# A routed expert layer on one Trainium2 core: the last two experts' results added by one-hot products, and a batch of rows split in two halves

## The chip, the core and the metric

The kernel runs on one core of one Trainium2 chip. The core has five engines with an instruction stream each: TensorE (PE, matrix products, results in PSUM), VectorE (DVE), ScalarE (ACT), GpSimd (POOL) and SyncE (SP, which here only issues DMAs). They meet through semaphores. The metric is the device time of one execution in microseconds (us), lower is better. A percentage is counted from the median before, 152.21 us.

## The reference, cut to what matters

There are 2 batches of 512 tokens with 128 features. A cross-attention over 154 context rows is added to `x`; then comes a layer of 8 experts, of which each token uses two.

```python
x = x + tanh(g_xattn) * xattn(layernorm(x), ctx)          # 16 heads
xt = layernorm(x)                                         # 1024 tokens, 128 features
topv, topi = top_k(softmax(xt @ Wr), 2); topv /= sum(topv)
keep = cumsum(onehot(topi), axis=0) <= 160                # 160 places for each expert and choice
h = gelu(xt @ W1[e] + b1[e]); y = h @ W2[e] + b2[e]       # 128 -> 512 -> 128, for each expert e
x = x + tanh(g_ffn) * sum(topv * keep * y)                # at most two y for each token
```

## The kernel before, in words

Each engine has its own function; their order is written out by hand, one instruction after the other. Attention and router come first and are not touched. Then the tokens are brought to their experts, in two batches of four tiles of 128 tokens (`blocks`).

**Rows out.** ACT's `normalised(1)` (L663) makes the normalised rows of the second batch, tile by tile; `high_of_rows(1)` (L670) rounds them to fp32r in one instruction, and DVE's `low_of_rows(1)` (L1308) takes what the rounding lost. A product in full precision is then three (or, where one side is exact, two) fp32r products of such high and low parts. POOL's `send` (L530) scatters the rows into a table `slots` in device memory by indirect DMA, two for each tile, 16 in all. When all have landed SP loads every expert's 320 rows back (L369, tile `xs`, three tiles of 128 places, the last one 64 long), with the token's number in column 128. Experts 0 and 1 do not wait for that: `gather_on_chip` (PE, L1029) picks their rows by one-hot products from `rows_part`, first half from batch 0, second from batch 1.

**Experts.** For each expert PE runs `gather` (L1055, transposes into `turn`), `up` (L1070), `down` (L1084) and `turn_results` (L1094, transposes back, into PSUM banks `sc1` and `av`). ACT does `high_rows` (L685), `hidden` (L704, GELU) and `add_bias` (L692). DVE does `low_rows` (L1434), `split_hidden` (L1456 and L1457, twice each), `low_weights` (L1465, L1466) and `results_out` (L1443), which multiplies by the place's weight into `y`, one of two buffers (profile name `p`). In turn e of DVE's last loop stand `low_rows(e+1)`, `results_out(e-2)`, `split_hidden(e)`; the last two `results_out` come behind the loop.

**Results back.** POOL sends each expert's three tiles of `y` by indirect DMA to a table `results` in device memory (L557, 24 sends). Experts 0 to 5 share two tables, one for each choice; experts 6 and 7 have a table each, so that four tables of 512 KB are cleared beforehand (L344). `results_out(e)` waits until the sends of expert e-2 have landed, since `y` has two buffers. SP reads the two choice tables when the sends of experts 0 to 5 have landed (L374), the table of expert 6 when that has landed (L377), that of expert 7 in four pieces at the end (L381). DVE adds all four to `X` (L1495 twice, L1497, L1502 in four pieces), and SP stores each piece (L384).

Of the kernel before, what the change touches and what calls it, by code (L numbers as in the profile page):

```python
# [26 lines left out]
F32 = mybir.dt.float32  # L27
# [23 lines left out]
ST = -(-SLOTS // P)  # L51
OWN_TABLE = (E - 2, E - 1)
TABLES = TOPK + len(OWN_TABLE)
PLACES = (E * SLOTS // P + 1) * P
# [21 lines left out]
def build(nc, x, ctxT, gx, gf, wqT, wkT, wvT, woT, wr, w1, b1T, w2, b2T, out):  # L76
    with ExitStack() as stack:
# [9 lines left out]
        slots = nc.dram_tensor("slots", (PLACES, ROW), F32, kind="Internal").ap()  # L87
        results = nc.dram_tensor("results", (TABLES * T, D), F32, kind="Internal").ap()

# [120 lines left out]
        choice_rows = xn_all[:, :].rearrange("p (k n d) -> p k n d", k=TOPK, n=NT)  # L210
        own_rows = p0_all[:, 0:2 * NT * D].rearrange("p (w n d) -> p w n d", w=2, n=NT)
        fin = X

        def gathered(e):
# [59 lines left out]
        back = [sem(f"back{n}") for n in range(2)]  # L274
        back_own = [sem(f"back_own{e}") for e in OWN_TABLE]
        padded, weights_ready, index_ready = sem("padded"), sem("weights_ready"), sem("index_ready")
        choice_in = [sem(f"choice_in{k}") for k in range(TOPK)]
        own_in, last_in = sem("own_in"), [sem(f"last_in{n}") for n in range(4)]
# [4 lines left out]
        res_d = results.rearrange("(g p n) d -> p g n d", g=TABLES, p=P)  # L283

# [3 lines left out]

        blocks = ((0, QT), (QT, NT))

        BESIDE = [(5, 0, 0), (6, 0, 2)]
# [38 lines left out]
        def _(sp):  # L330
# [58 lines left out]
        def _(pool):  # L389
# [108 lines left out]
            step(pool.memset(chosen_first[0:CAP - P, 1:2], 1.0))  # L498
            pool.memset(table_row[:, 0:OWN_TABLE[0], 0:1], 0.0)
            step(pool.memset(table_row[:, 0:OWN_TABLE[0], 1:ST], float(T)))  # L500
            step(pool.memset(table_row[0:CAP - P, 0:OWN_TABLE[0], 1:2], 0.0))
            for g, e in enumerate(OWN_TABLE):
                pool.memset(table_row[:, e, :], float((TOPK + g) * T))
            pool.iota(rows[:, :, D], pattern=[[1, NT]], base=0, channel_multiplier=NT,
# [37 lines left out]

            pool.wait_ge(laid, 16 * (1 + TABLES))
            pool.wait_ge(consts3, 2)
# [5 lines left out]

            for e in range(E):
                pool.wait_ge(index_ready, 1 if e <= ON_CHIP else 2)
                pool.wait_ge(y_ready, e + 1)
                landed = back_own[OWN_TABLE.index(e)] if e in OWN_TABLE else back[e % 2]
                for n in range(ST):
                    m = P if n < ST - 1 else LAST
                    nc.gpsimd.indirect_dma_start(  # L557
                        out=results, out_offset=bass.IndirectOffsetOnAxis(ap=result_of[0:m, e, n:n + 1], axis=0),
                        in_=y[0:m, e % 2, n, :], in_offset=None,
                        bounds_check=TABLES * T - 1, oob_is_err=False).then_inc(landed, 16)  # L560


        @block.scalar
        def _(act):
# [93 lines left out]

            def normalised(k):

                act.wait_ge(shift_ready, 1)
                for t in range(*blocks[k]):
# [3 lines left out]
            def high_of_rows(k):  # L666

                tiles = slice(*blocks[k])
                act.wait_ge(rows_ready, 1 + k * QT)
                act.activation(rows_part[:, 0, tiles, :], rows[:, tiles, 0:D], ACT.Copy).then_inc(rows_high, 1)  # L670

            high_of_rows(0)
# [4 lines left out]
            normalised(1)  # L677
            high_of_rows(1)

# [33 lines left out]
            for e in range(ON_CHIP, E):  # L713
# [3 lines left out]
                if e > ON_CHIP:  # L717
                    add_bias(e - 1)
            add_bias(E - 1)


        @block.tensor
        def _(pe):
# [295 lines left out]
            def gather_on_chip(e, k):  # L1019

                ps = gathered(e)
                pe.wait_ge(rows_split, k + 1)
                pe.wait_ge(sel_ready, 1 if k == 0 else e + 2)
                if k == 0:
                    pe.wait_ge(sc_free, 3 * NG)
                    pe.wait_ge(oT_ready, NG // 2)
                for t in range(*blocks[k]):
                    for part in range(2):
                        mm = pe.matmul(ps, rows_part[:, part, t, :], sel(e, t), start=(t == part == 0),  # L1029
                                       stop=(t == NT - 1 and part == 1), skip_group_check=True)  # L1030
                if k:
                    mm.then_inc(xsT_ps, 1)
# [87 lines left out]
        def _(dve):  # L1120
# [182 lines left out]

            def low_of_rows(k):

                tiles = slice(*blocks[k])
                dve.wait_ge(rows_high, k + 1)
                dve.tensor_tensor(rows_part[:, 1, tiles, :], rows[:, tiles, 0:D], rows_part[:, 0, tiles, :],  # L1308
                                  ALU.subtract).then_inc(rows_split, 1)
# [93 lines left out]
            copy_turned(attnT, 1)  # L1403
            low_of_rows(0)
            choose_and_add(1)
# [6 lines left out]
            select_rows(1, slice(0, 1))  # L1412
            low_of_rows(1)

# [22 lines left out]
            def results_out(e):  # L1437

                dve.wait_ge(y_ps, e + 1)
                dve.wait_ge(weights_ready, 1 if e <= ON_CHIP else 2)  # L1440
                if e >= 2:
                    dve.wait_ge(back[e % 2], 16 * ST * (e // 2))
                dve.tensor_tensor(y[:, e % 2, :, :], (sc1, av)[e % 2][:, 0:ST * D]  # L1443
                                  .rearrange("p (n d) -> p n d", d=D),
# [17 lines left out]
            def low_weights(e):  # L1462
# [18 lines left out]
            for e in range(ON_CHIP, E):  # L1481
# [55 lines left out]
```

## Time and profile before

| | before |
|---|---|
| median of 3 runs | 152.21 us (151.7 to 153.53) |
| profiled execution, its own time | 152.24 us |
| its span, first to last instruction | 150.5 us, 2102 instructions |
| PE / DVE / ACT / POOL busy | 112.4 / 100.1 / 67.9 / 86.3 us |
| mean granted TensorE clock | 0.943 of 2.4 GHz |

The span is the profiled execution seen by the instructions; its own time is 1.74 us longer. In the rows below times are microseconds from the span's start. A row of the timeline reads: start, length, engine, line, operation, output<-input, shapes, count; in brackets the idle time before it and what ended that. Several instructions of one line that follow each other are merged, and then the length is that of the group. A DMA_INDIRECT row of POOL is the time in which it writes the descriptors of one send; the data land later.

### The profile page before, as it was taken

How to read it: one execution, taken by the hardware profiler on the slowest of the kernel's cores; microseconds unless marked ns; L12 is line 12 of the kernel's file. 1: busy time of each engine (PE TensorE's matmuls, PEld its weight loads, DVE VectorE, ACT ScalarE, POOL GpSimd, SP SyncE). 2: the span in 40 equal slices, each digit the busy share in tenths (PEclk: the TensorE clock that was granted, in tenths of full speed). 3: DMA queues.
4: the chain of work that ended last, by engine and by line, in shares of the span. 5: the costliest groups of instructions: out<-in, count | busy, mean ns of one | idle time of the engine just before them, and what ended most of it. 6: DMA issues, size and time to landing. Idle time of an engine off the chain costs nothing.

```text
span 150.5 us, 2102 instructions
## 1 busy us (share of the span) xinstructions
PE 112.4 (75%) x644; PEld 78.3 (52%) x644; DVE 100.1 (66%) x269; ACT 67.9 (45%) x120; POOL 86.3 (57%) x133
## 2 busy tenths in 40 slices
PE   0339999899899998989959866987999999710000
PEld 0124765455455555774239436875899899600000
DVE  4695756857665655665947948795999997612342
ACT  5822476166270754145537585434865466100000
POOL 6589689999937101012577567800771678777500
PEclk9999999999999999969999999999999999996555
DMA  4999850013850000000299101138300011128445
GB/s 119 258 194 266 214 144 0 0 28 118 264 154 0 0 0 4 0 0 2 67 252 346 43 18 54 50 74 206 89 18 20 16 40 41 38 48 303 154 122 159
DMA packets 21722, 14.77 MB, mean 98 GB/s; under 512 B 3176, under 2 KB 19767, under 8 KB 21712
## 3 DMA queue, kind: packets, MB, share of 16 engines
q1 hardware_dynamic: 20144, 12.41, 31.0%
q0 software_dynamic: 1280, 2.10, 4.2%
q10 hardware_dynamic: 288, 0.13, 0.3%
q8 instruction: 5, 0.08, 0.2%
q14 instruction: 5, 0.04, 0.1%
HBM read 8.50 MB, written 6.43 MB: 99 GB/s over the span
## 4 chain that ended last, share of the span: by engine, by line
PE 36%; DVE 20%; issue 13%; DMA 10%; POOL 10%; ACT 4%; SPq 3%; POOLq 1%; DVEq 0%; ACTq 0%
PE turn L788 7%; POOL results L557 6%; PE av L844 5%; DVE top L1163 4%; PE turn L801 4%; POOL slots L530 3%; PE av L852 3%; DMA X<-x 3%; PE turn L807 2%; DMA results<-p,result_of 2%; PE sc L749 2%; DMA parts_all<-slots 2%; DVE shared L1457 2%; PE sc L820 2%; DMA p_all<-results 2%
## 5 line engine op out<-in xcount | busy, mean ns | idle before, releaser
L1163 DVE TENSOR_REDUCE top<-turn 128x3 fp32r<-128x462 f32 (+2 forms) x44 | 26.2, 606 | 14.7 <-PE turn L788 7.4
L557 POOL DMA_INDIRECT results<-p,result_of x24 | 25.3, 1054 | 18.4 <-DVE p L1443 12.0
L648 ACT ACTIVATE p_all<-sc 128x1024 f32<-128x1024 f32 x16 | 15.5, 1022 | 15.7 <-PE sc L820 15.6
L788 PE MATMUL turn<-shared,q_all 128*128 128x462 f32 (+2 forms) x44 | 21.1, 485 | 1.4 <-DVE top L1163 0.6
L530 POOL DMA_INDIRECT slots<-rows,slot_of x16 | 16.6, 1040 | 6.9 <-issue 5.1
L1070 PE MATMUL sc<-q_all,w_all 128*128 128x320 f32 x96 | 17.0, 319 | 1.5 <-issue 1.5
L521 POOL TENSOR_SCALAR_AFFINE_SELECT p_all<-p_all 128x512 f32<-128x512 f32 x8 | 5.1, 638 | 21.4 <-ACT p_all L648 21.4
L704 ACT ACTIVATE late<-sc,B 128x320 f32<-128x320 f32 x32 | 14.8, 528 | 5.3 <-PE sc L1070 5.3
L1070 PEld LDWEIGHTS sc<-q_all,w_all 128*128 128x128 f32 x96 | 14.2, 188 | 2.2 <-issue 1.9
L788 PEld LDWEIGHTS turn<-shared,q_all 128*128 128x128 f32 x44 | 8.8, 200 | 10.2 <-ACT q_pack_all L614 4.7
L1457 DVE TENSOR_TENSOR shared<-late,shared 128x640 fp32r<-128x640 f32 x16 | 13.2, 826 | 0.6
L844 PE MATMUL av<-p_all,late 128*32 128x512 f32 x64 | 8.9, 632 | 0.1
L1456 DVE CAST shared<-late 128x640 fp32r<-128x640 f32 x16 | 8.1, 505 | 0.6 <-ACT late L704 0.6
L614 ACT ACTIVATE q_pack_all<-turn 128x512 fp32r<-128x512 f32 x8 | 4.8, 600 | 5.1 <-PE turn L807 5.1
L449 POOL TENSOR_TENSOR shared<-kT_part,head_mask 128x1540 fp32r<-128x1540 f32 (+1 forms) x2 | 7.1, 3534 | 0.0
L801 PE MATMUL turn<-q_all,pack_q 128*128 128x512 f32 x16 | 6.6, 496 | 0.5
L427 POOL TENSOR_TENSOR rstd<-mean_var,half 128x4 f32<-128x4 f32 x4 | 4.2, 1039 | 4.6 <-DVE mean_var L1149 4.5
L852 PE MATMUL av<-p,late 128*128 128x384 f32 x16 | 6.8, 505 | 0.0
L743 PE MATMUL sc<-CT,WK 128*128 128x320 f32 x2 | 1.4, 820 | 5.9 <-DMA CT<-ctxT 5.9
L807 PEld LDWEIGHTS turn<-identr,top 128*128 128x128 f32 x32 | 5.2, 207 | 1.1 <-DVE top L1163 0.3
L632 ACT ACTIVATE late<-av 128x512 f32<-128x512 f32 x4 | 2.4, 597 | 7.2 <-PE av L852 7.2
L692 ACT ACTIVATE yT<-av,B 128x320 f32<-128x320 f32 x4 | 2.1, 529 | 7.2 <-PE av L1084 7.2
(205 smaller groups left out, 250.9 us busy)
## 6 DMA issues: line engine op xcount, KB each, us to landing
results<-zeros SPq DMA_DIRECT2D x4, 512.0 KB, 6.7
W<-w SPq DMA_DIRECT2D x8, 256.0 KB, 3.2
p_all<-w SPq DMA_DIRECT2D x8, 256.0 KB, 5.2
slots<-slot SPq DMA_DIRECT2D x1, 1386.0 KB, 10.6
parts_all<-slots SPq DMA_DIRECT2D x6, 198.0 KB, 3.7
xn_all<-results SPq DMA_DIRECT2D x2, 512.0 KB, 4.3
X<-x SPq DMA_DIRECT2D x2, 256.0 KB, 3.7
p_all<-results SPq DMA_DIRECT2D x1, 512.0 KB, 3.6
```

The source lines that it names most:

```text
L530: nc.gpsimd.indirect_dma_start(out=slots, out_offset=bass.IndirectOffsetOnAxis(ap=slot_of[:, c:c + 1], axis=0), in_=rows[:, t, :], in_offs ...
L557: nc.gpsimd.indirect_dma_start(out=results, out_offset=bass.IndirectOffsetOnAxis(ap=result_of[0:m, e, n:n + 1], axis=0), in_=y[0:m, e % 2, ...
L648: act.activation(p0[:, t, heads, :], sc[:, heads, :], ACT.Exp, scale=SCALE).then_inc(sc_free, 1)
L704: act.activation(hT[:, e % 2, c, :], sc[:, c, 0:SLOTS], ACT.Gelu, bias=B1[:, e, c:c + 1]).then_inc(h_ready, 1)
L788: mm = pe.matmul(o, qT[:, 0, b, qt * P:qt * P + P], kTr[:, b, h0:h0 + nh, 0:keys], start=True, stop=(qt >= 2), skip_group_check=True)
L801: pe.matmul(ps, pack_q[:, part, i].rearrange("p j s d -> p (j s d)"), qT[:, part, b, :], start=(part == 0), stop=False, skip_group_check=True)
L807: mm = pe.matmul(ps[:, t * P:t * P + P], top[:, t, 4 * i:4 * i + 4, :].rearrange("p j s -> p (j s)"), identr[:, :], start=False, stop=True ...
L844: pe.matmul(av[32 * j:32 * j + VW, :], v0[:, b].rearrange("p h d -> p (h d)")[:, at:at + VW], p0[:, g % 2, j, :], start=(g % 2 == 0), stop ...
L852: pe.matmul(av[:, P:S], v1[:, b].rearrange("p i j d -> p (i j d)")[:, at:at + 4 * VW], p1[:, g % 2, :], start=False, stop=True, skip_group ...
L1070: mm = pe.matmul(sc[:, c, 0:SLOTS], w1_part[:, e, wp, c * P:c * P + P], xsT[:, e % 2, xp, :], start=(wp == xp == 0), stop=(wp == 1))
L1163: dve.tensor_reduce(top[:, qt, h0:h0 + nh, 3 * HD], ps[:, 0:nh * keys].rearrange("p (h k) -> p h k", h=nh), AX.X, ALU.max).then_inc(turn_f ...
L1457: dve.tensor_tensor(hT_part[:, t, 1, c:c + 2, 0:SLOTS], h, hT_part[:, t, 0, c:c + 2, 0:SLOTS], ALU.subtract).then_inc(h_split, 1)
```

## The change

Two things are changed.

The results of experts 6 and 7 no longer go through device memory. DVE's `mark_tokens` compares the row of all 1024 token numbers (`token_row`, made once by POOL) with the token number of each place: a 128 x 1024 one-hot tile, three for each expert, written over weights that are no longer needed. DVE's `split_results` splits the weighted results into high and low fp32r parts. PE's `pick_results` multiplies these by the one-hots, summing both experts into the two `turn` banks (features x 512 tokens each): 24 products of 512 columns. ACT copies each bank to SBUF (`sumT`), PE turns it by four transposes (`turn_sums`), and DVE adds it to `X` from PSUM, in four pieces as before. With it go six sends of POOL, two table clears, the reads of L377 and L381 and the add of L1497, and `results_out` of experts 6 and 7 writes to a place of its own (`y_last`) and waits for no landing.

And ACT normalises and rounds the second batch in two pairs of tiles (`HALVES`), DVE splits each pair, and the second part of `gather_on_chip` waits for a pair, not for all four tiles.

```diff
-OWN_TABLE = (E - 2, E - 1)
-TABLES = TOPK + len(OWN_TABLE)
+STORED = E - 2
...
+        token_row = W1[:, :, :].rearrange("p n f -> p (n f)")
+        y_last = W2[:, :, :, :].rearrange("p n c d -> p (n c d)")[:, 0:2 * ST * D].rearrange(
+            "p (e n d) -> p e n d", e=2, n=ST)
+        sumT = late[:, 0:2 * QT * P].rearrange("p (h q) -> p h q", h=2)
+        def pick(e, n):
+            return w1_all[:, 2 * F * n:2 * F * n + T] if e == STORED else w2_low[:, n].rearrange("p w c d -> p (w c d)")
...
+        HALVES = ((QT, QT + 2), (QT + 2, NT))
...
                 if e == SPLIT_FIRST:
-                    for g in range(TOPK, TABLES):
-                        clear_table(g)
...
             for n in range(2):
-                sp.wait_ge(back[n], 16 * ST * (E - len(OWN_TABLE)) // 2)
+                sp.wait_ge(back[n], 16 * ST * STORED // 2)
             for k in range(TOPK):
                 sp.dma_start(choice_rows[:, k], res_d[:, k]).then_inc(choice_in[k], 16)
-            sp.wait_ge(w_late_split, E - SPLIT_FIRST)
-            sp.wait_ge(back_own[0], 16 * ST)
-            sp.dma_start(own_rows[:, 0], res_d[:, TOPK]).then_inc(own_in, 16)
-            sp.wait_ge(back_own[1], 16 * ST)
             n = NT // NPIECES
-            for c in range(NPIECES):
-                sp.dma_start(own_rows[:, 1, n * c:n * c + n], res_d[:, TOPK + 1, n * c:n * c + n]).then_inc(last_in[c], 16)
...
-            pool.wait_ge(laid, 16 * (1 + TABLES))
+            pool.wait_ge(laid, 16 * (1 + TOPK))
...                                           # behind the 16 sends of rows:
+            pool.iota(token_row, pattern=[[1, NT], [NT, P]], base=0, channel_multiplier=0,
+                      allow_small_or_imprecise_dtypes=True).then_inc(token_ready, 1)
-            for e in range(E):
+            for e in range(STORED):
...                                           # ACT
+            for pair in HALVES:
+                normalised(pair)
+                high_of_rows(*pair)
...
             add_bias(E - 1)
+            for h in range(2):
+                act.wait_ge(sum_ps, h + 1)
+                act.activation(sumT[:, h, :], turn[h][:, :], ACT.Copy).then_inc(sum_copied, 1)
...                                           # PE, gather_on_chip
-                pe.wait_ge(rows_split, k + 1)
+                if k == 0:
+                    pe.wait_ge(rows_split, 1)
...
                 for t in range(*blocks[k]):
+                    if k:
+                        pe.wait_ge(rows_split, 2 + (t - QT) // 2)
...
+            def pick_results(e, h):
+                pe.wait_ge(y_split, e - STORED + 1)
+                for n in range(ST):
+                    m = P if n < ST - 1 else LAST
+                    pe.wait_ge(pick_ready, ST * (e - STORED) + n + 1)
+                    for part in range(2):
+                        mm = pe.matmul(turn[h][:, :], y_part[e - STORED][0:m, part, n, :],
+                                       pick(e, n)[0:m, h * QT * P:(h + 1) * QT * P],
+                                       start=(e == STORED and n == part == 0),
+                                       stop=(e == E - 1 and n == ST - 1 and part == 1), skip_group_check=True)
+                if e == E - 1:
+                    mm.then_inc(sum_ps, 1)
+            def turn_sums(h):
+                pe.wait_ge(h_ready, FC * E)
+                pe.wait_ge(sum_copied, h + 1)
+                for n in range(QT):
+                    mm = pe.transpose(sc[:, h, n * P:n * P + P], sumT[:, h, n * P:n * P + P], identf[:, :])
+                mm.then_inc(sum_turned, 1)
             turn_results(E - 2)
             down(E - 1)
             turn_results(E - 1)
+            for e in range(STORED, E):
+                for h in range(2):
+                    pick_results(e, h)
+            for h in range(2):
+                turn_sums(h)
...                                           # DVE, results_out
-                if e >= 2:
+                if 2 <= e < STORED:
                     dve.wait_ge(back[e % 2], 16 * ST * (e // 2))
...
+            PICKS = {4: [(E - 2, 0)], 5: [(E - 2, 1), (E - 2, 2)], 6: [(E - 1, 0)]}
+            def mark_tokens(e, n):
+                m = P if n < ST - 1 else LAST
+                dve.wait_ge(token_ready, 1)
+                dve.tensor_scalar(pick(e, n)[0:m, :], token_row[0:m, :], xs[0:m, e, n, D:D + 1], None,
+                                  ALU.is_equal).then_inc(pick_ready, 1)
+            def split_results(e):
+                i = e - STORED
+                dve.wait_ge(y_ready, e + 1)
+                step(dve.tensor_copy(y_part[i][:, 0], y_last[:, i]))
+                dve.tensor_tensor(y_part[i][:, 1], y_last[:, i], y_part[i][:, 0], ALU.subtract).then_inc(y_split, 1)
...
                 split_hidden(e)
...
+                for tile in PICKS.get(e, ()):
+                    mark_tokens(*tile)
             results_out(E - 2)
+            split_results(E - 2)
+            mark_tokens(E - 1, 1)
+            mark_tokens(E - 1, 2)
             results_out(E - 1)
+            split_results(E - 1)
             for k in range(TOPK):
                 dve.wait_ge(choice_in[k], 16)
                 step(dve.tensor_tensor(fin[:, :, :], fin[:, :, :], choice_rows[:, k], ALU.add))
-            dve.wait_ge(own_in, 16)
-            step(dve.tensor_tensor(fin[:, :, :], fin[:, :, :], own_rows[:, 0], ALU.add))
...
-                dve.wait_ge(last_in[c], 16)
-                dve.tensor_tensor(fin[:, tiles, :], fin[:, tiles, :], own_rows[:, 1, tiles], ALU.add).then_inc(fin_ready, 1)
+                h, at = divmod(n * c, QT)
+                dve.wait_ge(sum_turned, h + 1)
+                dve.tensor_tensor(fin[:, tiles, :], fin[:, tiles, :], sc[:, h, at * P:(at + n) * P].rearrange(
+                    "p (n d) -> p n d", n=n), ALU.add).then_inc(fin_ready, 1)
```

## Rows read from the trace of the kernel before

**Rows 1.** Chain of waits, last part: start, us, what.

```profile
138.41 1.86 POOL results L557
140.57 3.18 DMA results<-p,result_of
```

**Rows 2.** Timeline of POOL: first send of results, then the 18 of experts 2 to 7.

```profile
105.74 1.07 POOL L557 DMA_INDIRECT results<-p,result_of  x1 [7.87 <-DVE p L1443]
...
117.33 1.27 POOL L557 DMA_INDIRECT results<-p,result_of  x1 [3.78 <-DVE p L1443]
...
125.63 1.02 POOL L557 DMA_INDIRECT results<-p,result_of  x1 [0.30 <-issue]
...
132.13 0.91 POOL L557 DMA_INDIRECT results<-p,result_of  x1 [0.30 <-issue]
...
140.57 0.94 POOL L557 DMA_INDIRECT results<-p,result_of  x1 [0.30 <-issue]
```

**Rows 3.** Timeline of all engines, from the choice tables' read to the stores.

```profile
134.33 0.82 SPq L374 DMA_DIRECT2D xn_all<-results  x2
138.19 2.53 DVE L1495 TENSOR_TENSOR X<-X,xn_all 128x1024 f32<-128x1024 f32 x2 [3.25 <-DMA xn_all<-results]
143.50 1.23 DVE L1497 TENSOR_TENSOR X<-X,p_all 128x1024 f32<-128x1024 f32 x1 [2.78 <-DMA p_all<-results]
146.13 0.76 DVE L1502 TENSOR_TENSOR X<-X,p_all 128x256 f32<-128x256 f32 x2 [1.40 <-DMA p_all<-results]
146.59 2.06 SPq L384 DMA_DIRECT2D out<-X  x4
```

**Rows 4.** Timeline, DVE in the last experts.

```profile
115.95 0.55 DVE L1443 TENSOR_TENSOR p<-sc,slot_weight 128x384 f32<-128x384 f32 x1
...
122.33 0.48 DVE L1434 TENSOR_TENSOR q_all<-turn,q_all 128x320 fp32r<-128x320 f32 x1
122.73 0.55 DVE L1443 TENSOR_TENSOR p<-sc,slot_weight 128x384 f32<-128x384 f32 x1
124.98 0.83 DVE L1457 TENSOR_TENSOR shared<-late,shared 128x640 fp32r<-128x640 f32 x1
126.62 0.56 DVE L1443 TENSOR_TENSOR p<-av,slot_weight 128x384 f32<-128x384 f32 x1 [0.81 <-DMA results<-p,result_of]
128.88 0.83 DVE L1457 TENSOR_TENSOR shared<-late,shared 128x640 fp32r<-128x640 f32 x1
```

**Rows 5.** Timeline, PE in the last experts.

```profile
124.55 1.49 PE L1070 MATMUL sc<-q_all,w_all 128*128 128x320 f32 x9
126.64 1.92 PE L1084 MATMUL sc<-shared,q_pack_all 128*128 128x320 f32 x12
132.10 0.55 PE L1094 MATMUL av<-identf,yT 128*128 128x128 f32 x3 [0.62 <-ACT yT L692]
```

**Rows 6.** Single lines: duration ns min/median/max, first and last start.

```profile
L1299 DVE TENSOR_SCALAR shared<-place_no,slot_f x16: 283/297/369, 85.6 to 92.9; 128x160 fp32r<-128x160 f32 x16
L1299 DVE TENSOR_SCALAR parts_all<-place_no,slot_f x8: 377/378/540, 72.8 to 75.0; 128x320 fp32r<-128x320 f32 x8
```

**Rows 7.** Group of instructions by shape: busy us, mean ns; idle before.

```profile
L584 ACT ACTIVATE q_all<-sc 128x512 fp32r<-128x512 f32 x2 | 1.2, 598 | 2.2 <-PE sc L749 2.2
```

**Rows 8.** Stretches: us, PE busy (count), granted clock, DMA share, GB/s.

```profile
64.00:65.00 1.00, 0.51 (x4) 1.00 0.00 0
66.00:67.00 1.00, 1.00 (x5) 0.50 0.00 0
88.00:89.00 1.00, 0.05 (x1) 1.00 0.19 68
136.00:137.00 1.00, 0.00 (x0) 0.87 0.90 307
```

**Rows 9.** Timeline, the second batch's rows and the loads behind them.

```profile
88.95 1.44 PE L1029 MATMUL sc<-shared,top 128*128 128x320 f32 x8 [1.28 <-DVE top L1308]
99.22 4.10 SPq L369 DMA_DIRECT2D parts_all<-slots  x8
```

More of the change, by code:

```diff
@@ L87, in build @@
         slots = nc.dram_tensor("slots", (PLACES, ROW), F32, kind="Internal").ap()
-        results = nc.dram_tensor("results", (TABLES * T, D), F32, kind="Internal").ap()
+        results = nc.dram_tensor("results", (TOPK * T, D), F32, kind="Internal").ap()
         X = sb("X", [P, NT, D])
@@ L210, in build @@
         choice_rows = xn_all[:, :].rearrange("p (k n d) -> p k n d", k=TOPK, n=NT)
-        own_rows = p0_all[:, 0:2 * NT * D].rearrange("p (w n d) -> p w n d", w=2, n=NT)
+        token_row = W1[:, :, :].rearrange("p n f -> p (n f)")
+        y_last = W2[:, :, :, :].rearrange("p n c d -> p (n c d)")[:, 0:2 * ST * D].rearrange(
+            "p (e n d) -> p e n d", e=2, n=ST)
+        sumT = late[:, 0:2 * QT * P].rearrange("p (h q) -> p h q", h=2)
         fin = X
+        def pick(e, n):
+            return w1_all[:, 2 * F * n:2 * F * n + T] if e == STORED else w2_low[:, n].rearrange("p w c d -> p (w c d)")
+        y_part = [pick(e, ST)[:, 0:2 * ST * D].rearrange("p (w n d) -> p w n d", w=2, n=ST)
+                  for e in range(STORED, E)]
         def gathered(e):
@@ L274, in build @@
         back = [sem(f"back{n}") for n in range(2)]
-        back_own = [sem(f"back_own{e}") for e in OWN_TABLE]
+        token_ready, pick_ready, y_split = sem("token_ready"), sem("pick_ready"), sem("y_split")
+        sum_ps, sum_copied, sum_turned = sem("sum_ps"), sem("sum_copied"), sem("sum_turned")
         padded, weights_ready, index_ready = sem("padded"), sem("weights_ready"), sem("index_ready")
         choice_in = [sem(f"choice_in{k}") for k in range(TOPK)]
-        own_in, last_in = sem("own_in"), [sem(f"last_in{n}") for n in range(4)]
         fin_ready, stored = sem("fin_ready"), sem("stored")
@@ L282, in build @@
         out_d = out.rearrange("(n p) d -> p n d", p=P)
-        res_d = results.rearrange("(g p n) d -> p g n d", g=TABLES, p=P)
+        res_d = results.rearrange("(g p n) d -> p g n d", g=TOPK, p=P)
         NPIECES = 4
         blocks = ((0, QT), (QT, NT))
+        HALVES = ((QT, QT + 2), (QT + 2, NT))
         BESIDE = [(5, 0, 0), (6, 0, 2)]
@@ L498, in _ @@
             step(pool.memset(chosen_first[0:CAP - P, 1:2], 1.0))
[L499 to L503, printed above, removed]
+            pool.memset(table_row[:, :, 0:1], 0.0)
+            step(pool.memset(table_row[:, :, 1:ST], float(T)))
+            step(pool.memset(table_row[0:CAP - P, :, 1:2], 0.0))
             pool.iota(rows[:, :, D], pattern=[[1, NT]], base=0, channel_multiplier=NT,
@@ L549, in _ @@
                 send(1, t)
-            for e in range(E):
+            pool.iota(token_row, pattern=[[1, NT], [NT, P]], base=0, channel_multiplier=0,
+                      allow_small_or_imprecise_dtypes=True).then_inc(token_ready, 1)
+            for e in range(STORED):
                 pool.wait_ge(index_ready, 1 if e <= ON_CHIP else 2)
                 pool.wait_ge(y_ready, e + 1)
-                landed = back_own[OWN_TABLE.index(e)] if e in OWN_TABLE else back[e % 2]
                 for n in range(ST):
@@ L559, in _ @@
                         in_=y[0:m, e % 2, n, :], in_offset=None,
-                        bounds_check=TABLES * T - 1, oob_is_err=False).then_inc(landed, 16)
+                        bounds_check=TOPK * T - 1, oob_is_err=False).then_inc(back[e % 2], 16)
         @block.scalar
@@ L657, in _, with normalised, high_of_rows @@
                     exp_of_difference(0)
-            def normalised(k):
+            def normalised(tiles):
                 act.wait_ge(shift_ready, 1)
-                for t in range(*blocks[k]):
+                for t in range(*tiles):
                     act.activation(rows[:, t, 0:D], x1[:, t, :], ACT.Identity, bias=shift[:, t:t + 1],
                                    scale=rstd[:, t:t + 1]).then_inc(rows_ready, 1)
-            def high_of_rows(k):
-                tiles = slice(*blocks[k])
-                act.wait_ge(rows_ready, 1 + k * QT)
+            def high_of_rows(t0, t1):
+                tiles = slice(t0, t1)
+                act.wait_ge(rows_ready, 1 + max(0, t1 - QT))
                 act.activation(rows_part[:, 0, tiles, :], rows[:, tiles, 0:D], ACT.Copy).then_inc(rows_high, 1)
-            high_of_rows(0)
+            high_of_rows(*blocks[0])
             copy_values(NG // 2 - 1)
@@ L1302, in select_rows, with low_of_rows @@
                 last.then_inc(sel_ready, 1)
-            def low_of_rows(k):
-                tiles = slice(*blocks[k])
-                dve.wait_ge(rows_high, k + 1)
+            def low_of_rows(n, t0, t1):
+                tiles = slice(t0, t1)
+                dve.wait_ge(rows_high, n + 1)
                 dve.tensor_tensor(rows_part[:, 1, tiles, :], rows[:, tiles, 0:D], rows_part[:, 0, tiles, :],
@@ L1403, in _ @@
             copy_turned(attnT, 1)
[L1404 removed]
+            low_of_rows(0, *blocks[0])
             choose_and_add(1)
@@ L1412, in _ @@
             select_rows(1, slice(0, 1))
-            low_of_rows(1)
+            for n, pair in enumerate(HALVES):
+                low_of_rows(1 + n, *pair)
             def results_and_weights(batch):
@@ L1440, in results_out @@
                 dve.wait_ge(weights_ready, 1 if e <= ON_CHIP else 2)
-                if e >= 2:
+                if 2 <= e < STORED:
                     dve.wait_ge(back[e % 2], 16 * ST * (e // 2))
-                dve.tensor_tensor(y[:, e % 2, :, :], (sc1, av)[e % 2][:, 0:ST * D]
+                dve.tensor_tensor(y[:, e % 2, :, :] if e < STORED else y_last[:, e - STORED], (sc1, av)[e % 2][:, 0:ST * D]
                                   .rearrange("p (n d) -> p n d", d=D),
```

2 lines of the change are left out of this document (removed).

## The prediction

> **What bounds the kernel now.** I read the chain of waits first, from its end: the last link is a DMA of POOL's last send of results [rows 1], so the end is set by the way through device memory. Then POOL's timeline. The sends of experts 2 to 7 stand back to back from 117.33 to 140.57, about 1.30 us each where only the issue stands between them (five steps from 125.63 to 132.13 take 6.50), though PE's last result is there at 132.65 [rows 2, 5]. So in this stretch POOL, not PE, sets the pace, and each expert sent costs 3.9 us. Third, what comes behind. The read of the two choice tables is issued at 134.33, when the sends of expert 5 have landed, 1.29 us behind the end of the one at 132.13 (0.91 long). DVE gets them at 138.19 and has both added at 140.72. Then it waits 2.78 us for the table of expert 6, adds it, waits again for that of expert 7, and only at 146.13 starts the four last adds; the last of four stores follows and the span ends at 150.5 [rows 2, 3]. The reader is to see that between 140.72 and 146.13 nothing happens but what experts 6 and 7 need.
>
> **The change, part by part.** The sum goes against the profiled execution, 152.24 us, 1.74 above its span and level with the median of 152.21.
>
> Removed: the last six sends, two table reads and one add of 1.23 us. If nothing else moved, the four adds would start at 140.72 instead of 146.13.
>
> Added ahead of that, on DVE: four one-hot comparisons within the experts' loop, one in turn 4, two in turn 5, one in turn 6. None of 128 x 1024 is in the trace. The same kind at 160 and 320 columns takes 297 and 378 ns [rows 6], 0.51 ns for a column more: 0.73 us at 1024 as an estimate. The upper bound is an add of that size, 1.27 us (2.53 for two) [rows 3]; the lower is 0.38, no dearer than 320 columns. I take 0.73, as the two rows are the same operation with the same kinds of operands. Successive DVE instructions overlap by some 0.07 (122.33 + 0.48 reaches past 122.73) [rows 4], so 0.67 each in a full queue.
>
> Who waits for that: `results_out(4)` ends at 123.28 now and has three comparisons ahead of it, so 125.29. A send starts some 0.83 us behind its result where POOL is free (expert 2's result is there at 115.95 + 0.55, its first send at 117.33 [rows 2, 4]). So expert 4 can be sent at 126.12 instead of 125.63: **0.5 us later**. `results_out(5)` ends at 125.81 + 4 x 0.67 + 0.55 = 129.04, ready for 129.87; POOL comes to it at 126.12 + 3.9 = 130.0, so no more is lost. PE loses little: `up(7)` started at 124.55 and its rows now come at about 122.73 + 2.0 = 124.7 [rows 4, 5].
>
> The read of the choice tables follows the last send of expert 5, so it also moves by 0.5, and DVE has both added at **141.2**. From there four adds of 0.38 (two in 0.76) [rows 3]; from PSUM I take the same. Now they need wait for no table, which closes a hole between the second and third; the stores then go at SP's pace, 2.06 us for four. That is worth 0.25.
>
> Added on the other way, PE's, which must be done by 141.2. `split_hidden(7)` ended at 129.71 (128.88 + 0.83) and stood 2.5 us behind `results_out(5)`, so it ends at 131.55; then half of `down(7)` (1.0), ACT's bias (0.62) and the turn (0.55) [rows 5] give the last result at 133.8, 1.1 later than now. On DVE meanwhile: results of expert 6 (0.5), their split (0.41 and 0.55), two comparisons (1.35), results and split of expert 7 (1.45), done at 135.8. PE's 24 products of 512 columns: 12 of 320 took 1.92 us [rows 5], so 0.256 each at 512 and 6.1 in all; the bound below is one column a cycle at 2.4 GHz, 5.1, above it the lower clock level (a rival). They run from 133.8 to 139.9; the first 12 need only expert 6, so DVE's 135.8 is in time for the rest. Then ACT's copy of the second bank (0.60) [rows 7], with 0.3 for the product's tail, and four transposes (0.65, from three in 0.55): the second half of the sums stands at **141.5**, the first at 140.6. DVE asks for them at 141.2 + 0.76 = 142.0 and at 141.2. So PE's work is hidden with half a microsecond to spare; what is late next is PE, and any delay over that shows in the end.
>
> POOL's new `iota` comes behind the row sends, where POOL idles 7.87 us before the first result [rows 2]; even several us there would be covered. The table clears are long past when the tail begins, and nothing of the tail waits for them: nothing.
>
> The pairs of rows: PE waited 1.28 us for the split of the rows at 88.95. With pairs it may start up to that much earlier. The loads of the other experts' rows are issued at 99.22 [rows 9], when POOL's sixteenth row send has landed, and POOL's first send still waits for the first tile only. The rounding now put between tiles delays the third tile by at most the 0.6 us of a 512-column copy [rows 7], while POOL has four sends (5 us) to do first. So I take nothing; the ends are a gain of 1.28 and no loss, since all of it runs under POOL's sends.
>
> **The sum**: 152.24 - (146.13 - 141.2) - 0.25 = **147.1 us**, 3.4% less.
>
> A rule speaks against this. The rows first: a send beside DVE's busy loop takes 1.02 at 125.63 against 0.94 for the last one, but one that began under DVE's large add took 1.86 [rows 1, 2]. So DVE can hold up descriptors by 0.9 us, and usually does by 0.1.
> The Trainium skill, page "SBUF — State Buffer", section "SBUF: two separate sides", has it that VectorE in its two-port mode and GpSimd lock each other out of a shared port for a whole instruction, so that GpSimd can't write descriptors meanwhile; by that each comparison would stop the sends for its length, the sum would be 149.5, and the 1.02 us of the send beside DVE's busy loop bears it out only in small part.
>
> **Rivals.**
> (A) As forecast, 147.1. Its own range is 145.3 to 148.6: below by the 0.5 of send delay and the 1.28 of the pairs; above by a PE that is 1.5 late. Chance 0.63.
> (B) The comparisons stop the sends. Four of 0.73, all ahead of expert 5's last send, are 2.9 instead of 0.5 on the choice tables: 149.5. For it the send of 1.86, against it the sends beside DVE's casts. Chance 0.10. (It is the mechanism that the page above names.)
> (C) The comparisons run at the add's rate, 1.2 in the queue. `results_out(4)` ends at 126.9, `results_out(5)` at 131.2, and expert 5's sends begin at 132.0 instead of 129.53 (125.63 and three steps): 2.5 later, so 149.1. Against it the slope of rows 6. Chance 0.05.
> (D) TensorE's clock falls during the products. It fell to 0.50 from 65 on behind thin work (0.51 busy at 64), and again at 136 to 137, after PE's last work at 132.65; it did not fall where PE stood nearly still for one us at 88 [rows 8]. The new PE tail has gaps of about 0.6 us between short pieces. At 1.2 GHz the 24 products cost 10.3, the transposes twice as much: second half at 146.1, two adds 0.76, then 2.46 to the end as now, and 1.74: 151.1. Chance 0.13.
> (E) The other side: the clock falls already at `up(7)`, since DVE's comparisons starve PE from 124.7 on. `up(7)` with its turn then takes 4.1, `down(6)` and `down(7)` 3.2 each, their turns with the bias 1.5 each, so the last result comes at 138.2; products to 148.5, sums at 150.5, end at 153.7, time 155.4. It decides once PE falls to the lower level ahead of 126 or so; against it, PE is full up to 128 now. Chance 0.05.
> (F) The time doesn't move: the one-hot way and the sums cost what the tables cost, by delays that I can't place. Around 152; chance 0.04.
>
> **How the numbers follow.** The time is A's, 147.1. The range runs from A's bounds, from 145.4, since both gains in full are unlikely, up to D, 151.2; it leaves out E, F and little more. Two per cent, about what a measurement of this kernel tells from no change, are 149.2 and 155.3. Faster: nearly all of A, half of B and C: 0.71. Within: D, F and the rest: 0.24. Slower: E: 0.05.
>
> **What would show it.** In the profile after: 18 sends, expert 4's first 0.5 later than 125.63 and the choice read at 134.8; comparisons of about 0.73 (1.2 means C); sends of 1.0 beside them (1.7 means B); granted clock 1.00 until 141 (0.50 means D or E); PE's second group of transposes done ahead of DVE's third add. If DVE stands waiting for the transposes, PE has become the end and my slack of 0.5 was wrong. If experts 2 and 3 start earlier than now, the pairs gave something that I took as nothing. A wait of DVE for a choice table beyond 139 would mean that the read, not POOL, was the price.

## The result

The changed kernel takes 148.44 us (median of 10 runs, 147.06 to 151.21), the kernel before 152.01 beside it (10 runs, 151.13 to 154.5): a ratio of 0.9736, 95% interval 0.9684 to 0.9788. Two later sets of runs of the same kernel gave 0.9777 (0.9703 to 0.9852) and 0.9813 (0.9755 to 0.9871). The ratios leave out executions in a slower state, more than 1.5% above the fastest of their kernel, so they differ a little from those of the medians (0.9765 here). The forecast was 147.1, a ratio of 0.966: the measured median is 1.3 us longer, inside the forecast range of 145.4 to 151.2, and the forecast ratio lies just below the interval.

The profiled execution took 147.69 us, with a span of 145.9 us against 150.5. That pair has to be read with care. In the profile before, TensorE's clock fell to 0.50 behind the first batch's router, between 65 and 68 us [rows 8], and in the profile after it did not. The change is not shown to be the cause: ahead of that point it takes away only two table clears and two small memsets, and of the eleven further profiles eight show the fall, among them kernels with and without the one-hots. In those eight the first batch's last row send begins at 83.1 to 85.4 us, in the others at 81.4 to 81.7. So I measure from fixed points behind it: from the start of the second batch's last row send to the start of expert 2's first send of results ("the front"), and from there to the last instruction ("the tail").

| us | before | after | after, two more profiles |
|---|---|---|---|
| front | 20.73 | 22.03 | 21.19, 21.46 |
| tail | 33.17 | 29.09 | 28.85, 28.93 |
| of the tail, to the issue of the choice read | 17.00 | 18.35 | 18.34, 18.34 |

The tail is 4.1 us shorter; the front is 0.5 to 1.3 longer. Now the rows. First POOL's timeline of the kernel after (columns as in [rows 2]), with two of DVE's casts that fall on a send, and three of its comparisons (L1511):

```profile
116.81 1.27 POOL L558 DMA_INDIRECT results<-p,result_of  x1 [4.20 <-DVE p L1479]
...
120.87 1.27 POOL L558 DMA_INDIRECT results<-p,result_of  x1 [0.30 <-issue]
121.21 0.49 DVE L1492 CAST shared<-late 128x640 fp32r<-128x640 f32 x1
...
125.62 1.27 POOL L558 DMA_INDIRECT results<-p,result_of  x1 [0.91 <-DVE p L1479]
125.96 0.49 DVE L1492 CAST shared<-late 128x640 fp32r<-128x640 f32 x1
...
127.20 0.97 POOL L558 DMA_INDIRECT results<-p,result_of  x1 [0.30 <-issue]
127.23 0.75 DVE L1511 TENSOR_SCALAR w_low<-W,parts_all 128x1024 fp32r<-128x1024 f32 x1
128.47 1.15 POOL L558 DMA_INDIRECT results<-p,result_of  x1 [0.30 <-issue]
...
132.34 1.40 DVE L1511 TENSOR_SCALAR w_low<-W,parts_all 128x1024 fp32r<-128x1024 f32 x2
132.53 1.34 POOL L558 DMA_INDIRECT results<-p,result_of  x1 [0.31 <-issue]
```

There are 18 sends. Expert 4's first (125.62) waits 0.91 for its result and comes 8.81 us behind expert 2's, where it was 8.30: the half microsecond that was forecast. But the sends behind that point grew: 1.27, 1.15 and 1.34 (at 125.62, 128.47 and 132.53) where they took 1.02, 0.99 and 0.91 before. The one at 120.87 grew too, from 1.00 to 1.27, but that cost nothing, as POOL then waited for expert 4's result anyway. The end of the chain of waits, and the other engines there:

```profile
132.53 2.56 DMA results<-p,result_of
...
135.16 3.86 DMA xn_all<-results
139.04 1.23 DVE X L1553
...
140.33 1.24 DVE X L1553
...
141.59 0.42 DVE X L1559
```

```profile
133.08 3.62 PE L1129 MATMUL turn<-w_all 128*128 128x512 f32 x12
...
136.63 3.64 PE L1129 MATMUL turn<-w_low 128*128 128x512 f32 x12
...
141.05 0.63 PE L1141 MATMUL sc<-identf,late 128*128 128x128 f32 x4 [0.19 <-ACT late L724]
141.59 1.42 DVE L1559 TENSOR_TENSOR X<-X,sc 128x256 f32<-128x256 f32 x4
142.04 1.97 SPq L385 DMA_DIRECT2D out<-X  x4
```

The end is still the way through the two choice tables: last send, read, two adds, four adds, stores. PE's second group of transposes ends at 141.68, and DVE's third add, the first that needs it, starts some 0.7 behind 141.59: hidden, with 0.6 to spare.

What made the front longer stands in three rows of DVE, POOL and PE, and two stretches of PE's clock (columns as in [rows 8]):

```profile
95.05 2.11 DVE L1492 CAST shared<-late 128x640 fp32r<-128x640 f32 x1 [0.55 <-ACT late L706]
95.75 1.06 POOL L550 IOTA W<- 128x1024 f32 x1
...
98.06 2.41 PE L1092 MATMUL av<-shared,w_low 128*128 128x320 f32 x12 [0.69 <-DVE shared L1493]
```

```profile
102.00:104.00 2.00, 1.06 (x4) 0.79 1.13 312
104.00:106.00 2.00, 2.00 (x9) 0.50 0.37 107
```

A cast that takes 0.48 elsewhere took 2.11, and ended 0.35 behind POOL's new iota; PE then waited for DVE, and in this execution its clock fell between 103 and 107.

### The profile page after: what moved, and what is told of

Same layout as the page of the kernel before. It is cut to its first block, busy times and chain, and to the rows that moved or that the text cites. A ratio compares the mean times of both kernels' runs of the same rounds, so it can differ in the third digit from the quotient of the medians.

```text
span 145.9 us, 2161 instructions
## 1 busy us (share of the span) xinstructions
PE 120.5 (83%) x676; PEld 82.6 (57%) x676; DVE 106.5 (73%) x279; ACT 69.5 (48%) x123; POOL 81.2 (56%) x126
## 4 chain that ended last, share of the span: by engine, by line
PE 36%; DVE 28%; DMA 11%; issue 10%; POOL 6%; ACT 3%; SPq 3%; POOLq 1%; DVEq 0%; ACTq 0%
PE turn L793 7%; PE av L849 5%; DVE top L1198 4%; DVE shared L1493 3%; POOL slots L529 3%; PE turn L806 3%; PE av L857 3%; DMA xn_all<-results 3%; DMA X<-x 3%; DVE shared L1492 2%; PE turn L812 2%; DMA parts_all<-slots 2%; PE sc L754 2%; PE sc L825 2%; DMA results<-p,result_of 2%
## 5 line engine op out<-in xcount | busy, mean ns | idle before, releaser
L558 POOL DMA_INDIRECT results<-p,result_of x18 | 19.5, 1084 | 17.6 <-DVE p L1479 13.0
L1078 PE MATMUL sc<-q_all,w_all 128*128 128x320 f32 x96 | 18.4, 338 | 1.2 <-issue 1.2
L1078 PEld LDWEIGHTS sc<-q_all,w_all 128*128 128x128 f32 x96 | 15.4, 204 | 2.1 <-issue 1.6
L1492 DVE CAST shared<-late 128x640 fp32r<-128x640 f32 x16 | 9.4, 587 | 1.0 <-ACT late L706 1.0
L806 PE MATMUL turn<-q_all,pack_q 128*128 128x512 f32 x16 | 6.1, 462 | 0.5
L1553 DVE TENSOR_TENSOR X<-X,xn_all 128x1024 f32<-128x1024 f32 x2 | 2.5, 1226 | 3.9 <-DMA xn_all<-results 3.9
```

Of the source, the lines that this page charges most:

```text
L558: nc.gpsimd.indirect_dma_start(out=results, out_offset=bass.IndirectOffsetOnAxis(ap=result_of[0:m, e, n:n + 1], axis=0), in_=y[0:m, e % 2, ...
L806: pe.matmul(ps, pack_q[:, part, i].rearrange("p j s d -> p (j s d)"), qT[:, part, b, :], start=(part == 0), stop=False, skip_group_check=True)
L1078: mm = pe.matmul(sc[:, c, 0:SLOTS], w1_part[:, e, wp, c * P:c * P + P], xsT[:, e % 2, xp, :], start=(wp == xp == 0), stop=(wp == 1))
L1492: step(dve.tensor_copy(hT_part[:, t, 0, c:c + 2, 0:SLOTS], h))
```

## The experiments

The theory was the prediction's: the one-hot way shortens the tail, the pairs are worth nothing. Open were the front (the iota, or chance?), the longer sends, and whether PE was really not the end. The first four kernels ran on one chip.

**The pairs alone**: the kernel before with `HALVES` and its waits, results of experts 6 and 7 as before.

```diff
+            for pair in HALVES:
+                normalised(pair)
+                high_of_rows(*pair)
```

> The kernel before with the pairs of rows alone (results of experts 6 and 7 still through device memory). Theory as predicted: PE begins the second half of the on-chip gather up to 1.3 us earlier, but the loads of the other rows are still issued when POOL's sixteenth row send has landed, so ratio 0.995 to 1.005 and the issue of the loads at 2.5 to 3 us behind the last row send, as in the kernel before. Rival (the pairs carry part of the gain): ratio 0.990 to 0.994, and expert 2's first send of results comes 1 us or more earlier, counted from the first row send of the second batch.

Ratio 0.9989 (0.9947 to 1.0031). Its timeline:

```profile
87.08 1.02 POOL L531 DMA_INDIRECT slots<-rows,slot_of  x1 [1.85 <-ACT rows L664]
87.83 1.79 PE L1034 MATMUL sc<-shared,top 128*128 128x320 f32 x8 [0.31 <-DVE top L1313]
...
98.82 1.44 SPq L370 DMA_DIRECT2D parts_all<-slots  x3
```

PE starts the gather 0.75 us behind the batch's first row send, before it was 1.73 (88.95 against 87.22): a whole microsecond earlier. The loads are still issued when the sixteenth send (here at 96.52) has landed, and the front is 20.47 against 20.73. The gain ends in a wait for that landing. (The issue is 2.30 behind that send's start, less than the 2.5 expected, because the send took 0.97 and not 1.27; from its end it is 1.33, before 1.35.) Its tail up to the choice read is the same program as before and takes 16.74 against 17.00, with expert 4's first send at 7.95 against 8.30: so by 0.3 us the base moves from one execution to the next.

**The one-hot way alone.**

```diff
-        HALVES = ((QT, QT + 2), (QT + 2, NT))
+        HALVES = ((QT, NT),)
...
-                        pe.wait_ge(rows_split, 2 + (t - QT) // 2)
+                        pe.wait_ge(rows_split, 2)
```

> The changed kernel with the pairs taken back (one group of four tiles), all of the one-hot way kept. Theory as predicted: same as the changed kernel, ratio to before 0.968 to 0.979. Rival (the pairs carry part of the gain): 0.980 to 0.985. A third way: with rows split later, DVE's casts fall elsewhere against POOL's new iota and the clock drop at 103 us of the changed kernel's profile goes or grows.

Ratio 0.978 (0.9721 to 0.9839), level with the changed kernel's 0.9777 in the same set, though the interval reaches into the rival's range. The third way of the expectation holds too: the iota fell on another cast (1.14 us here), the clock stays at 1.00 there, and the front is 20.97.

**The iota earlier.**

```diff
+                if g == SPLIT_FIRST:
+                    pool.wait_ge(w_split, SPLIT_FIRST)
+                    pool.iota(token_row, pattern=[[1, NT], [NT, P]], base=0, channel_multiplier=0,
+                              allow_small_or_imprecise_dtypes=True).then_inc(token_ready, 1)
...                                           # behind the row sends:
-            pool.iota(token_row, ...)
```

> The changed kernel with POOL's iota of 1024 token numbers moved from behind the row sends into the attention, in POOL's idle time behind the split of expert 3's weights. Theory: in the changed kernel the iota (1.06 us at 95.75) held DVE's cast (2.11 us instead of 0.48), PE stood still behind it and its clock fell for 4 us; with the iota away the cast takes 0.5, the clock stays at 1.00 from 90 to 110, and the time falls by 0.7 to 1.6 us, ratio 0.960 to 0.968. Rival (the cast lies beside the loads' latency, the clock fell by chance): ratio as the changed kernel, 0.970 to 0.978, though the cast is short.

> The changed kernel itself, beside the three others, as their control. Ratio 0.968 to 0.979 by its first ten runs. If the clock drop behind the iota is its own and not chance, the profile shows the cast at about 2 us again, and a granted clock below 1.00 between 96 and 110.

Ratios 0.9736 (0.9673 to 0.9798) and, for the control, 0.9777 (0.9703 to 0.9852): the ratio lies in the rival's range and not in the theory's 0.960 to 0.968, and the intervals overlap, so the times alone show no gain. The place does. The kernel with the early iota, then the control:

```profile
95.13 0.49 DVE L1493 CAST shared<-late 128x640 fp32r<-128x640 f32 x1 [0.56 <-ACT late L707]
```

```profile
95.33 2.12 DVE L1492 CAST shared<-late 128x640 fp32r<-128x640 f32 x1 [0.55 <-ACT late L706]
96.02 1.07 POOL L550 IOTA W<- 128x1024 f32 x1
```

The cast is back at 0.49. Over all profiles the front is 20.4 to 20.8 in the five with the iota early, as in the two kernels without it (20.73 and 20.47), and 21.0 to 22.0 in the six with it late; the means are 20.6 and 21.4. So the iota costs the front about 0.8 us. The theory was wrong that the clock fall belongs to it: the control has the same stall and a clock of 1.00 there, with a front of 21.19, and in the four others the clock stays at 1.00 there too; only the profile with a front of 22.03 shows the fall. In its new place the iota holds nothing up: it runs beside a reduction of DVE out of PSUM, which takes 0.64 us, as it does without it.

```profile
51.92 0.64 DVE L1199 TENSOR_REDUCE top<-turn 128x3 fp32r<-128x462 f32 x1 [0.89 <-PE turn L794]
52.01 1.02 POOL L543 IOTA W<- 128x1024 f32 x1
```

**Narrow comparisons**: each looks at 8 of the 1024 token numbers, so the sums of experts 6 and 7 are not the reference's.

```diff
-                dve.tensor_scalar(pick(e, n)[0:m, :], token_row[0:m, :], xs[0:m, e, n, D:D + 1], None,
+                dve.tensor_scalar(pick(e, n)[0:m, 0:8], token_row[0:m, 0:8], xs[0:m, e, n, D:D + 1], None,
```

> The changed kernel with each of the six comparisons made over 8 columns in place of 1024 (the rest of the one-hot tiles is left as it lay in memory, so the sums of experts 6 and 7 are not the reference's); all waits, products and sends stay. Theory: the four comparisons in the loop cost the choice tables 1.35 us (0.5 by later results of expert 4, the rest by sends that are held while a comparison or a cast runs), so from expert 2's first send to the issue of the choice read it takes 16.7 to 17.2 us instead of 18.35, no send behind expert 3's takes over 1.1 us but the one under a cast, and the end comes 1.2 to 1.5 us earlier. Rival (the sends are stretched by the casts alone, as in the kernel before, and the comparisons cost their 0.5): 17.7 to 18.0 and 0.5 us earlier.

To the read 16.91, tail 27.37, 1.48 less than the control's 28.85: as the theory had it, and the rival's 17.7 is out; the two profiles without comparisons have 17.00 and 16.74. (Its total, ratio 0.9798, 0.975 to 0.9846, does not show the gain, and no changed kernel ran beside it. The stretch ahead of the last row send alone takes 94.8 to 98.7 us over the 13 profiles, and its profile has the clock's fall behind 65; that this hides the gain is not shown.) Its sends:

```profile
117.93 1.27 POOL L558 DMA_INDIRECT results<-p,result_of  x1 [3.78 <-DVE p L1479]
...
122.11 1.02 POOL L558 DMA_INDIRECT results<-p,result_of  x1 [0.30 <-issue]
...
125.93 0.97 POOL L558 DMA_INDIRECT results<-p,result_of  x1 [0.30 <-issue]
...
132.64 0.91 POOL L558 DMA_INDIRECT results<-p,result_of  x1 [0.30 <-issue]
```

Expert 4's first send is back at 8.0 behind expert 2's, and the long sends in the places of 120.87, 125.62 and 132.53 are gone; only the third of expert 4 is still long, 1.22.

**Half the products.**

```diff
-                    for part in range(2):
+                    for part in range(1):
...                                           # `stop` at the last of these
```

> The changed kernel with the low part of the split results left out of the products: 12 products in place of 24 (results of experts 6 and 7 rounded to fp32r). Theory: PE's way has about 0.6 us to spare, so the sums stand 3.6 us earlier and the end stays: 28.6 to 29.1 us from expert 2's first send to the last instruction. Rival (PE sets the end after all, by contention or by its slower products of 0.30 us): 1 us or more less.

The sums stood 22.12 us behind expert 2's first send, 2.75 earlier (not the 3.6 expected: the twelve products took 0.37 each), and the tail is 28.93, as in the changed kernel: PE is not the end.

**The last two comparisons behind the split of expert 7** (on top of the early iota), run once and later timed.

```diff
             split_results(E - 2)
-            mark_tokens(E - 1, 1)
-            mark_tokens(E - 1, 2)
             results_out(E - 1)
             split_results(E - 1)
+            mark_tokens(E - 1, 1)
+            mark_tokens(E - 1, 2)
```

> The kernel with the early iota, and with the last two comparisons of expert 7 moved behind the split of its results, so that they no longer run beside expert 5's last send. Theory of the held sends: that send takes 0.91 to 1.0 us instead of 1.34, and the issue of the choice read comes 0.3 to 0.45 us earlier (17.9 to 18.05 from expert 2's first send); the end follows, unless PE's products of expert 7, which need the comparisons, come later. Rival (the length of that send has another cause): 1.34 again, 18.3.

> The kernel with the early iota and only the last two comparisons moved, timed this time. Theory: read 17.93 and end 28.5 us from expert 2's first send, as in its single run; ratio 0.963 to 0.972. Rival (the gain on the tables' way does not show in the time): as the changed kernel beside it.

The last send and the adds:

```profile
133.72 0.91 POOL L559 DMA_INDIRECT results<-p,result_of  x1 [0.30 <-issue]
...
139.55 2.59 DVE L1554 TENSOR_TENSOR X<-X,xn_all 128x1024 f32<-128x1024 f32 x2 [2.13 <-DMA xn_all<-results]
```

The send takes 0.91 instead of 1.34, the read comes at 17.93 and the tail is 28.51: the rival for that send is out. Timed, the ratio is 0.9733 (0.9692 to 0.9774), just outside the range I had written, beside a control of 0.9813 (0.9755 to 0.9871).

**The choice tables in four pieces**, on top of that.

```diff
+            for h in range(2):
+                for k in range(TOPK):
+                    part = slice(QT * h, QT * h + QT)
+                    sp.dma_start(choice_rows[:, k, part], res_d[:, k, part]).then_inc(choice_in[TOPK * h + k], 16)
```

> The kernel before this one, and the two choice tables read in four DMAs of half a table each (first both tables for the first four tiles), added by DVE in four halves. Theory: DVE now waits for 1 MB to land and only then has 2.5 us of adds; with halves three of four adds run under the read, so the choice adds end 0.4 to 0.8 us earlier and then PE's sums are the end; from expert 2's first send to the last instruction 27.9 to 28.3 us; ratio to the kernel before 0.958 to 0.968. Rival (the smaller DMAs land later by as much, or PE's sums were no later than DVE): no gain over the early iota alone, 0.968 to 0.976.

Missed: 0.9754 (0.9707 to 0.98), tail 28.65, no better than the whole tables.

```profile
137.07 1.76 SPq L383 DMA_DIRECT2D xn_all<-results  x4
...
140.11 1.42 DVE L1558 TENSOR_TENSOR X<-X,xn_all 128x512 f32<-128x512 f32 x2 [1.55 <-DMA xn_all<-results]
...
142.11 1.42 DVE L1558 TENSOR_TENSOR X<-X,xn_all 128x512 f32<-128x512 f32 x2 [0.58 <-DMA xn_all<-results]
```

The first half is added 0.6 earlier (3.0 us behind the issue against 3.6), but the second lands 5.0 behind it, when the adds of whole tables are about half done (those run from 3.6 to 6.2 us behind the issue): SP's four issues take 1.76 instead of 0.81, and two adds more are two starts more. DVE waits 0.58 between the halves, and its choice adds end 6.5 us behind the issue.

**The comparisons late**: early iota, one comparison in turn 6, the five others behind DVE's last split.

```diff
-            PICKS = {4: [(E - 2, 0)], 5: [(E - 2, 1), (E - 2, 2)], 6: [(E - 1, 0)]}
+            PICKS = {6: [(E - 2, 0)]}
...
             split_results(E - 2)
-            mark_tokens(E - 1, 1)
-            mark_tokens(E - 1, 2)
+            mark_tokens(E - 2, 1)
+            mark_tokens(E - 2, 2)
             results_out(E - 1)
             split_results(E - 1)
+            for n in range(ST):
+                mark_tokens(E - 1, n)
```

> The kernel with the early iota, and five of the six comparisons moved behind DVE's last split of the loop (one stays in turn 6, where DVE stood idle 0.8 us in the kernel before), so that expert 4's and 5's results and sends are as in the kernel before. Theory (both the later results and the held sends come from the comparisons in the loop): 16.8 to 17.3 us from expert 2's first send to the choice read, 27.4 to 27.9 to the end, PE's sums at 23.7 to 24.3 now as late as the tables; ratio to the kernel before 0.955 to 0.966. Rival (what is taken from the tables' way is added to PE's, since all comparisons of expert 7 now come last): sums at 25 or later, end at 28.5 to 28.9, ratio as that of the early iota.

> The changed kernel, as control of the two others on the same chip: ratio 0.970 to 0.979; 18.3 us to the choice read, 28.8 to 29.1 to the end; DVE's cast under the iota at 2.1 us.

Ratio **0.9638** (0.9573 to 0.9702), 145.87 us, against the changed kernel's 0.9813 (0.9755 to 0.9871) in the same set: this version beats both kernels. Not all of that is shown to be its own: the two profiles are 4.5 us apart, of which tail and front make 1.0 and 0.7, and 2.8 lie ahead of the last row send, where the control's clock falls behind 65 and this one's does not. (The control's ratio lies above the 0.970 to 0.979 expected of it; its tail and its cast of 2.12 are as expected.)

```profile
123.89 1.02 POOL L559 DMA_INDIRECT results<-p,result_of  x1 [0.30 <-issue]
...
129.14 1.32 POOL L559 DMA_INDIRECT results<-p,result_of  x1 [0.30 <-issue]
...
129.53 1.44 DVE L1512 TENSOR_SCALAR w_all<-W,parts_all 128x1024 fp32r<-128x1024 f32 x2
...
133.03 0.81 SPq L381 DMA_DIRECT2D xn_all<-results  x2
...
138.62 0.63 PE L1142 MATMUL sc<-identf,late 128*128 128x128 f32 x4 [0.19 <-ACT late L725]
139.27 1.41 DVE L1562 TENSOR_TENSOR X<-X,sc 128x256 f32<-128x256 f32 x4
```

Expert 4's first send is 8.29 behind expert 2's, as before the change; the read comes at 17.43 (a little later than expected, as one send of expert 5 is held to 1.32 by two comparisons that begin beside it) and the tail is 27.90. DVE's adds from PSUM begin at 139.27, right behind its choice adds; PE's second sums end at 139.25, and the third add, the first that needs them, starts at 139.94. So the tables' way is still the end, by 0.7 us, and the rival is out.

## Why the prediction was right or wrong

**What bounds and where the gain comes from: right.** The tail is shorter because the last six sends and the reads behind them are gone from its end, and the choice tables still set it; the kernel with the one-hot way alone has the same tail (28.93). Removed work and the moved adds came as summed: the read took 3.88 us from issue to add (3.86 before), the adds 2.51, the four from PSUM 0.36 each (0.38 taken).

**Later results of expert 4: right, to the hundredth by luck.** A comparison takes 0.75 (0.73 taken), expert 4's result is there 7.98 behind expert 2's first send (7.96 summed), and its first send comes 0.51 later than in the profile before (0.5). Against the pairs alone it is 0.86, as the sends of expert 3 were shorter there.

**Sends beside the comparisons: mis-sized.** My sum kept the sends as long as they were; rival B, which named the mechanism, had each comparison stop them for its whole length, 2.9 us in all. Measured was a choice read 1.35 later: 0.51 by expert 4's result, and 0.84 by the three longer sends behind it. That it hangs on the comparisons is shown (narrow ones give back 1.44, two moved ones give back 0.41). How is shown in part: a send takes 0.25 to 0.43 longer when a cast or comparison begins 0.34 to 0.5 us behind its start (120.87, 125.62, 132.53), and at two of these it is DVE's old cast, moved by the comparisons to another place against POOL. Against B's whole length, the comparison at 127.23 begins with a send that stays at 0.97.

The step that failed is a reading. I took the 1.02 us at 125.63 for a send beside DVE's busy loop, but most of it lies in the 0.81 us in which DVE stands idle ahead of 126.62 [rows 4]. Two sends of the kernel before that a cast of DVE joined 0.35 behind their start took 1.27 (117.33 [rows 2]) and 1.22; one that a cast joined 0.11 behind took 0.99:

```profile
124.11 1.22 POOL L557 DMA_INDIRECT results<-p,result_of  x1 [0.30 <-issue]
124.46 0.48 DVE L1456 CAST shared<-late 128x640 fp32r<-128x640 f32 x1
...
128.24 0.99 POOL L557 DMA_INDIRECT results<-p,result_of  x1 [0.30 <-issue]
128.35 0.49 DVE L1456 CAST shared<-late 128x640 fp32r<-128x640 f32 x1
```

**POOL's iota: wrong.** I took it as nothing, since POOL was idle there. POOL was; DVE was not, and its cast stood still until the iota was done. It cost the front about 0.8 us, and the step that failed is that I took the idle time of the engine that runs it as all the cover it needs.
The Trainium skill, page "SBUF — State Buffer", section "SBUF: two separate sides", which I had weighed for the sends alone, says that VectorE in a two-port mode and a GpSimd instruction exclude each other for a whole instruction, and that the one that starts first goes first. For the iota this case agrees that one stands still (2.11 us against 0.49 without it), but by the rows it is the cast, which starts 0.7 us ahead. For the sends it agrees only in part (0.25 to 0.43 of a 0.49 to 0.75 us instruction).

**Stores: mis-sized**, 0.06 instead of 0.25: from the first of the four adds to the end it was 4.37 and is 4.31, since SP's four issues take 1.97 (2.06 before) though the hole between the adds is closed.

**PE's way: hidden, as forecast, but the slack came out by luck.** The last result came 16.52 us behind expert 2's first send (16.5 summed). The products took 0.30 each instead of 0.256, 7.2 us for 24 instead of 6.1, and the second sums stood at 24.87 instead of 24.2. DVE asked for them 0.8 later than summed too, because of the longer sends, so 0.6 was to spare (0.5 forecast). With sends of the old length, by an estimate from these numbers, PE would have been late by about 0.3. The clock stayed at 1.00 until 142, so D and E did not come.

**The pairs: right**, nothing, and for the reason given. **C** is out by the 0.75 us rows.

The sum by measured terms: 5.2 forecast, less 0.8 for the sends, 0.8 for the iota and 0.2 for the stores is 3.4 us; the medians differ by 3.6. What remains is less than the spread ahead of the last row send, 94.8 to 98.7 us over the profiles, most of which goes with the clock's fall behind 65; I cannot resolve it further. Why that fall comes in some executions and not in others stays open.

## What to carry to other kernels

An idle engine is not free room: ask also which other engine's instruction it can hold up, and look for a place where it holds up none; here that was beside a reduction of VectorE out of PSUM. Work added to an engine ahead of a queue of sends is paid twice, once in the result that comes later and once in the sends that it meets; move it behind the last result that the queue waits for, up to the point where the other way becomes the end (not reached here, with 0.7 us left). And where a chance event moves a span by more than the change does, measure between two fixed points on either side of the change.

## What I had not expected of the hardware

POOL's iota of 1024 columns (1.06 us) held a cast of DVE for 1.6 us, in five profiles of five with the same order (2.11 or 2.12 each). The cast's record starts 0.7 ahead of the iota's, so the rows do not tell who came first; spans on POOL are rough. A send of results that DVE's cast joined 0.32 to 0.35 us behind its start took 1.21 to 1.28, each time in all the profiles; two that it joined 0.37 and 0.39 behind took 0.98 and 1.00. A product of 512 columns with its own weight load took 0.30 us at full clock, where 320 columns took 0.16. And reading the choice tables by four DMAs of 256 KB brought the second half 5.0 us behind the first issue, no earlier than about 4.9 for all of it by two of 512 KB.
